# A ternary feed-forward layer with its GpSimd work moved to VectorE and ScalarE, and the projection before it begun in the attention

### What does this kernel compute?

```python
def layer_norm(x):                       # EPS = 1e-06
    return (x - mean(x)) / sqrt(var(x) + EPS)
def absmax_quant(x):                     # Q_B = 128
    gamma = max(abs(x), axis=-1)
    x_hat = clip(x * Q_B / gamma, -Q_B + EPS, Q_B - EPS)
    return x_hat * gamma / Q_B
def ternarize_weights(w):
    gamma = mean(abs(w))
    return sign(round(w / (gamma + EPS))) * gamma
def bitlinear(x, w):
    return einsum('bsd,od->bso', absmax_quant(layer_norm(x)), ternarize_weights(w))
# feed-forward: x + bitlinear(gelu(bitlinear(LN(x), w_fc)), w_proj)
#   w_fc is 2048 x 512, w_proj 512 x 2048
```

### What was edited?

The signs come from two operations over row pairs (128x1024): VectorE computes w / (gamma + eps) + 12582912, which rounds to an integer, and ScalarE takes Sign with a bias of -12582912. Both weights are done beside the projection and its last tiles. Centering moves to ScalarE (as mean minus x, the sign turned back in the scale), both clips to VectorE; the tiny operations of the scales are fewer. Four splits of the projection's input, the threshold and the first two value matrices move into the last attention units. The GpSimd stage of the feed-forward is gone. Cut to its core:

```diff
 def act_x(e):
-                if st % 4 == 3 and 0 <= st // 4 < 16:
+                if st % 3 == 2 and st // 3 < 16:
...
+                if st in (52, 54, 56, 58):
+                    ox_hi(e, (st - 52) // 2)
+            value_hi(e, 0)
+            value_hi(e, 1)
 def dve_x(e):
...
+                if st in (53, 55, 57, 59):
+                    ox_lo(e, (st - 53) // 2)
+            threshold(e)
+            value_lo(e, 0)
+            value_lo(e, 1)
-        def ternarize(e, m, c):
...
-            e.tensor_scalar(above[:, :], w_rows(raw, m, c), gam[:, m, 6:7], None, A.is_gt)
-            e.scalar_tensor_tensor(out=w_rows(ter, m, c), in0=w_rows(raw, m, c), scalar=gam[:, m, 7:8], in1=above[:, :],
-                                   op0=A.is_lt, op1=A.subtract)
-        def ternarize_pool(e, c):
...
+        def rounded(e, m, j):
+            e.wait_ge(*upon(f"sp_raw{m}{j}"))
+            e.tensor_scalar(w_pair(raw, m, j), w_pair(raw, m, j), gam[:, m, 6:7], MAGIC, A.mult, A.add)
+        def signs(e, m, j):
+            e.wait_ge(*upon("dve_round", m, j))
+            e.activation(w_pair(ter, m, j), w_pair(raw, m, j), ACT.Sign, bias=gam[:, m, 7:8], scale=1.0)
+        def sign_at(c):
+            return {**{2 + j: (0, j) for j in range(8)}, 10: (1, 7), **{11 + j: (1, j) for j in range(7)}}.get(c)
 def quant_center(e, t):
-            e.tensor_scalar(xz[t % 4][:, :], x[:, t, :], qmv[:, t % 4, 0:1], None, A.subtract)   # POOL
+            e.activation(xz[t % 4][:, :], x[:, t, :], ACT.Identity, bias=qmv[:, t % 4, 0:1], scale=-1.0)
-        def quant_clip(e, t):                                                                  # POOL
-            e.tensor_scalar(z, z, qrs[:, t % 4, 5:6], 128.0, A.mult, A.min)
-            e.tensor_scalar(z, z, -128.0, None, A.max)
+        def quant_scale(e, t):                                                                 # VectorE
...
+            e.tensor_scalar(z, z, qrs[:, k, 6:7], -1.0, A.mult, A.mult)
+            e.tensor_scalar(z, z, 128.0, -128.0, A.min, A.max)
...
 def dve_ox(e):
             for c in range(OX):
+                if c + 2 < OX:
+                    value_lo(e, c + 2)
+                if sign_at(c):
+                    rounded(e, *sign_at(c))
+                if c + 4 < OX:
+                    ox_lo(e, c + 4)
             for t in range(NT):
                 quant_sums(e, t)
+                if sign_at(OX + t):
+                    rounded(e, *sign_at(OX + t))
                 if t:
-                    quant_largest(e, t - 1)
+                    quant_scale(e, t - 1)
 def dve_ffn(e):
+            def scale(f):
+                k = f % 2
+                for h in range(2):
+                    e.wait_ge(*upon("act_f", "center", f, h))
+                    e.tensor_reduce(rs[:, k, 4 + h:5 + h], Gb[f % 3][:, 2 * h:2 * h + 2, :]..., AX.X, A.max, ...)
...
+                e.tensor_scalar(g_of(f), g_of(f), rs[:, k, 7:8], -1.0, A.mult, A.mult)
+                e.tensor_scalar(g_of(f), g_of(f), 128.0, -128.0, A.min, A.max)
...
-        def pool_ffn(e):
-            for c in range(DVE_TER1, 10):
-                ternarize_pool(e, c)
-            for t in range(NT):
-                e.tensor_scalar(g_, g_, rs[:, t % 2, 5:6], 128.0, A.mult, A.min)
-                e.tensor_scalar(g_, g_, -128.0, None, A.max)
-                for c in range(10 + 3 * t, min(13 + 3 * t, 16)):
-                    ternarize_pool(e, c)
```

More of the change, by code:

```diff
@@ L135, in build @@
         wgh = misc("wgh", [128, 2, 64], R)
+        mvl = misc("mvl", [P, 2, 2])
+        rsl = misc("rsl", [P, 2, 8])
         nmr = misc("nmr", [S, 4, 8], R)
@@ L161, in build @@
         PX = [at(f"PX{i}", [125, 2, 3, S], F, rSCR + 12032 + i * 2688) for i in range(2)]
-        VX = [at(f"VX{i}", [128, 2, D], R, rSCR + i * 4096) for i in range(4)]
+        VX = [at(f"VX{i}", [128, 2, D], R, rSCR + o) for i, o in enumerate((17408, 0, 4096, 8192))]
         wsum = [at(f"wsum{i}", [128, 1024], F, rXT + i * 4096) for i in range(4)]
@@ L968, in pe_x @@
                     last.then_inc(*done("pe_x", "pv", u))
+                if st == UX + 2:
+                    e.wait_ge(*upon("act_x", "exp", UX - 1))
+                    e.wait_ge(*upon("act_mag", 15))
+                    e.matmul(PS[:, 2, 0:16], C("ones"), gam[:, :, 8:16], start=True, stop=True).then_inc(*done("pe_thr"))
+                    value_of(e, 0)
+                    value_of(e, 1)
         def act_x(e):
@@ new lines, in ox_lo, with value_bank, value_of @@
+        def ox_lo(e, c):
+            e.wait_ge(*upon("act_ox", "hi", c))
+            e.tensor_tensor(ox_part(1, c), ox_src(c), ox_part(0, c).bitcast(F), A.subtract).then_inc(*done("dve_ox", "lo", c))
+        def value_bank(j):
+            return PS[:, j if j < 2 else 7, :]
+        def value_of(e, j):
+            k = first_ox + j
+            w = has_w(e, k)
+            if j == 2:
+                e.wait_ge(*upon("dve_x", "o", UX - 1))
+            elif j > 2:
+                e.wait_ge(*upon("dve_ox", "v", j - 1))
+            mm3(e, value_bank(j), w[:, 0, 0:128], w[:, 1, 0:128], w[:, 0, 128:640], w[:, 1, 128:640], True,
+                True).then_inc(*done("pe_ox", "v", j))
+            freed[k] = "pe_ox", "v", j
@@ new lines, in value_hi, with value_lo @@
+        def value_hi(e, j):
+            e.wait_ge(*upon("pe_ox", "v", j))
+            e.wait_ge(*(upon("pe_ox", "c", j - 4) if j > 3 else upon("pe_x", "tr", UX - 1)))
+            e.activation(VX[j % 4][:, 0, :], value_bank(j), ACT.Copy).then_inc(*done("act_ox", "v", j))
+        def value_lo(e, j):
+            e.wait_ge(*upon("act_ox", "v", j))
+            e.tensor_tensor(VX[j % 4][:, 1, :], value_bank(j), VX[j % 4][:, 0, :].bitcast(F),
+                            A.subtract).then_inc(*done("dve_ox", "v", j))
@@ L1033, in w_rows, with w_pair, threshold @@
         def w_rows(which, m, c):
             return which[m][0][:, c, :] if m == 0 or c < 14 else which[m][1][:, c - 14, :]
-        def dve_threshold(e):
+        def w_pair(which, m, j):
+            return which[m][0][:, 2 * j:2 * j + 2, :] if m == 0 or j < 7 else which[m][1][:, :, :]
+        def threshold(e):
             e.wait_ge(*upon("pe_thr"))
-            e.tensor_reduce(gam[:, :, 4], PS[:, 7, 0:16].rearrange("p (m q) -> p m q", m=2), AX.X, A.add).then_inc(*done("dve_thr", "sum"))
+            e.tensor_reduce(gam[:, :, 4], PS[:, 2, 0:16].rearrange("p (m q) -> p m q", m=2), AX.X, A.add).then_inc(*done("dve_thr", "sum"))
+            e.memset(gam[:, :, 7], -MAGIC).then_inc(*done("dve_thr", "magic"))
@@ L1056, in build @@
-        DVE_TER1 = 8
-        def ternarize_pool(e, c):
[L1059 to L1065, removed]
+            e.tensor_scalar(gam[:, :, 6], gam[:, :, 5], 1e-6, None, A.add).then_inc(*done("dve_thr", "eps"))
@@ new lines, in threshold @@
+            e.wait_ge(*upon("dve_thr", "eps"))
+            e.reciprocal(gam[:, :, 6], gam[:, :, 6]).then_inc(*done("dve_thr", "inv"))
+            e.wait_ge(*upon("dve_thr", "inv"))
+        def rounded(e, m, j):
+            e.wait_ge(*upon(f"sp_raw{m}{j}"))
+            e.tensor_scalar(w_pair(raw, m, j), w_pair(raw, m, j), gam[:, m, 6:7], MAGIC, A.mult, A.add).then_inc(*done("dve_round", m, j))
+        def signs(e, m, j):
+            e.wait_ge(*upon("dve_round", m, j))
+            e.activation(w_pair(ter, m, j), w_pair(raw, m, j), ACT.Sign, bias=gam[:, m, 7:8], scale=1.0).then_inc(*done("act_sign", m, j))
@@ L1077, in quant_sums, with quant_center @@
             e.wait_ge(*upon("dve_fq", "mv", t))
[L1078 to L1083, removed]
-            e.wait_ge(*upon("dve_fq", "max", t))
-            e.reciprocal(qrs[:, k, 5:6], qrs[:, k, 4:5]).then_inc(*done("dve_fq", "rm", t))
-            e.wait_ge(*upon("dve_fq", "rm", t))
-            e.tensor_scalar(qrs[:, k, 5:6], qrs[:, k, 5:6], 128.0, None, A.mult).then_inc(*done("dve_fq", "rm128", t))
+            e.tensor_scalar(qrs[:, k, 0:1], qmv[:, k, 1:2], 1.0 + 1e-6, 1e-11, A.mult, A.add).then_inc(*done("dve_fq", "var", t))
+        def quant_center(e, t):
+            e.wait_ge(*upon("dve_fq", "mv", t))
+            if t > 3:
+                e.wait_ge(*upon("pe_fq", t - 4))
+            e.activation(xz[t % 4][:, :], x[:, t, :], ACT.Identity, bias=qmv[:, t % 4, 0:1], scale=-1.0).then_inc(*done("act_fq", "z", t))
+        def quant_scale(e, t):
+            k, z = t % 4, xz[t % 4][:, :]
+            e.wait_ge(*upon("act_fq", "z", t))
+            e.tensor_reduce(qrs[:, k, 4:5], z, AX.X, A.max, apply_absolute_value=True).then_inc(*done("dve_fq", "max", t))
+            e.wait_ge(*upon("dve_fq", "max", t))
+            e.tensor_scalar(qrs[:, k, 5:6], qrs[:, k, 4:5], 1.0 / 128.0, None, A.mult).then_inc(*done("dve_fq", "step", t))
+            e.wait_ge(*upon("dve_fq", "step", t))
+            e.reciprocal(qrs[:, k, 6:7], qrs[:, k, 5:6]).then_inc(*done("dve_fq", "rstep", t))
+            e.wait_ge(*upon("dve_fq", "rstep", t))
```

(137 more changed lines are left out.)

114 lines of the change are left out of this document (24 added, 90 removed).

### What did one profiled run look like?

How to read it: one execution, slowest core, us unless ns; L and a number is a source line. 1 busy time by engine, 2 the same in 40 slices (tenths; PEclk the granted TensorE clock), 3 DMA queues, 4 the chain that set the end, 5 groups by cost and what they waited for, 6 DMA issues and landing times.

```text
span 1853.0 us, 24251 instructions
## 1 busy us (share of the span) xinstructions
PE 1670.4 (90%) x9652; PEld 1375.3 (74%) x9652; DVE 1089.7 (59%) x1829; ACT 705.4 (38%) x1207; POOL 663.6 (36%) x370
## 2 busy tenths in 40 slices
PE   5998999779999999974787999899878899999999
PEld 4897667568778887753576998687657788877887
DVE  5544564962277665687575765636476655555455
ACT  2112554212376664424351114623253433434342
POOL 2962442900000003599763763322241232222221
PEclk9998999979999999996898999999899999999999
DMA  4210003113231103500000110011000111111111
GB/s 127 69 58 1 2 2 107 42 41 111 67 103 45 46 12 123 188 12 0 1 0 1 58 52 29 11 46 33 19 19 29 40 46 52 57 46 40 57 55 43
DMA packets 28019, 87.48 MB, mean 47 GB/s; under 512 B 4090, under 2 KB 4090, under 8 KB 27655
## 3 DMA queue, kind: packets, MB, share of 16 engines
q1 hardware_dynamic: 27908, 85.94, 14.4%
HBM read 84.10 MB, written 1.84 MB: 46 GB/s over the span
## 4 chain that ended last, share of the span: by engine, by line
PE 73%; DVE 12%; ACT 6%; POOL 4%; issue 3%; DMA 2%; SPq 0%; ACTq 0%; DVEq 0%; POOLq 0%
PE PS L248 16%; PE PS L250 15%; PE PS L249 15%; PE PS L253 5%; PE PS L948 4%; PE PS L966 4%; PE PS L841 3%; PE PS L515 2%; PE PS L1284 1%; PE PS L1519 1%; DMA kvr<-in_ctxK 1%; ACT Sk L583 1%; DVE XT L675 1%; PE PS L1507 1%; ACT PT L575 1%
## 5 line engine op out<-in xcount | busy, mean ns | idle before, releaser
L294 POOL TENSOR_TENSOR HL<-stg,HL 128x1024 fp32r<-128x1024 f32 (+2 forms) x109 | 237.0, 2176 | 864.1 <-ACT HL L289 837.1
L248 PE MATMUL PS<-XT,HL 128*128 128x448 f32 x608 | 225.8, 371 | 10.7 <-DVE XT L331 8.4
L250 PE MATMUL PS<-XT,HL 128*128 128x448 f32 x608 | 224.1, 369 | 0.0
L249 PE MATMUL PS<-XT,HL 128*128 128x448 f32 x608 | 224.1, 369 | 0.0
L289 ACT ACTIVATE HL<-stg 128x1024 fp32r<-128x1024 f32 (+2 forms) x109 | 102.7, 945 | 308.2 <-PE PS L250 288.0
L248 PE MATMUL PS<-HL,XT 128*128 128x512 f32 (+1 forms) x380 | 141.1, 371 | 23.1 <-DVE XT L675 21.7
L249 PE MATMUL PS<-HL,XT 128*128 128x512 f32 (+1 forms) x380 | 137.9, 363 | 0.0
L250 PE MATMUL PS<-HL,XT 128*128 128x512 f32 (+1 forms) x380 | 137.7, 362 | 0.0
L248 PEld LDWEIGHTS PS<-XT,HL 128*128 128x128 f32 x608 | 115.4, 190 | 23.0 <-DVE XT L331 7.8
L249 PEld LDWEIGHTS PS<-XT,HL 128*128 128x128 f32 x608 | 115.5, 190 | 9.9
L250 PEld LDWEIGHTS PS<-XT,HL 128*128 128x128 f32 x608 | 115.3, 190 | 9.7
(11 more groups left out here) (296 smaller groups left out, 3943.7 us busy)
## 6 DMA issues: line engine op xcount, KB each, us to landing
stg<-in_wst SPq DMA_DIRECT2D x85, 512.0 KB, 3.5
stg<-in_wst SPq DMA_DIRECT2D x16, 352.0 KB, 3.1
stg<-in_wst SPq DMA_DIRECT2D x16, 320.0 KB, 3.1
wsum<-in_wfc SPq DMA_DIRECT2D x8, 512.0 KB, 4.6
wsum<-in_wpj SPq DMA_DIRECT2D x8, 512.0 KB, 3.6
raw<-in_wfc SPq DMA_DIRECT2D x8, 512.0 KB, 3.9
stg<-in_wst SPq DMA_DIRECT2D x16, 256.0 KB, 2.5
raw<-in_wpj SPq DMA_DIRECT2D x7, 512.0 KB, 4.8
```

Of the source, the lines that this page charges most:

```text
L248: e.matmul(out, lh, rh, start=start, stop=False)
L249: e.matmul(out, lh, rl, start=False, stop=False)
L250: return e.matmul(out, ll, rh, start=False, stop=stop)
L294: e.tensor_tensor(slot(k)[:, 1, 0:n], stg[k % NSTG][:, 0:n], slot(k)[:, 0, 0:n].bitcast(F), A.subtract).then_inc(*done("pool_w", k))
```

### What were the times without the change?

| | before |
|---|---|
| median of 3 runs | 1849.4 us (1849.09 to 1850.43) |
| profiled execution | 1854.74 us, span 1853.0 us |
| PE busy | 1670.4 us (90%) |
| DVE busy | 1089.7 us (59%) |
| ACT busy | 705.4 us (38%) |
| POOL busy | 663.6 us (36%) |
| chain that ended last | PE 73%, DVE 12%, ACT 6%, POOL 4% |

### What happened to the run time?

Run time went down by 2.3%.

| | before | changed |
|---|---|---|
| median | 1849.39 us (1849.09 to 1850.43) | 1806.51 us (1804.95 to 1807.74) |
| profiled execution | 1854.74 us, span 1853.0 us | 1806.95 us, span 1805.1 us |
| PE / DVE / ACT / POOL busy, us | 1670.4 / 1089.7 / 705.4 / 663.6 | 1662.6 / 1059.3 / 725.2 / 490.5 |

The ratio is 0.9767, with a 95% interval of 0.9750 to 0.9784: faster by 42.9 us, 2.3%.

A forecast was written before the change was run, and what follows sets the result against it. GpSimd was taken to pace the kernel where the change acts, holding TensorE's first down product. The terms, 37 + 2 + 5 - 3 = 41 us less, gave 1808 us, between 1795 and 1824.

The forecast's parts named there:

- The main step: Ahead of the first down product: GpSimd's queued clips and sign rows free it only at 890.95 us; without them near 854.
- The 37 us: First down product of the feed-forward: begins near 854 instead of 891 us, 37 us less.
- the early start: Projection started inside the attention: closes a gap of about 5 us before it; the added attention work costs 1 or 2.
- a step of 18.4 us: Full feed-forward steps: 18.4 instead of 19.30 us, with 4.4 us of clips on VectorE; 1 to 3 us less over four.
- VectorE held up beside GpSimd: Feed-forward step: VectorE's 128x1 scale takes 4.37 us, held up by GpSimd's 7.17 us pass; that wait goes.
- The strongest way to the other side: Feed-forward clips: VectorE's wide passes take 12.58 us a tile, not 4.4; time near 1866 us; chance of slower 0.03.

### Why was the prediction right, and which steps of it were not?

The forecast was 1808 us, between 1795 and 1824; measured were 1806.5 us. The main step held, though it was measured between two unlike moments; two other terms were wrong, and they cancelled by luck.

**The main cause: GpSimd did two jobs one behind the other.** The prediction said that GpSimd's clips and sign rows, in one queue, held the first down product until 890.95 us, and that it would begin near 854. The queue is right, and the product began at 850.80 us. From the projection's first residual add to the feed-forward's first took 107.6 us before and 67.7 after, 40 of the 47.9 us between the two profiled spans. That it was the joint queue is shown by putting work back into the changed kernel: with the feed-forward's clips alone back on GpSimd, in their old form, it took 1814.3 us, with the second weight's signs alone made as before 1814.6 us, and with both back 1844.5 us, against 1806.5 us as changed and 1850 us before. With both back TensorE waited 17.4 us again for the last sign row. The prediction did not see that either return alone is cheap, 8.5 and 6.5 us: 12.6 us of clips delay only the first tile, since a later tile's clips are needed two steps on, and without the clips GpSimd's last sign row was ready at 862.99 us, in time. What the signs alone cost came from the eight rows that VectorE makes itself, so that part of the cause is VectorE's queue and not GpSimd's.

**The 37 us compared two different moments.** The prediction took the 37 us from "near 854 instead of 891 us". At 891.09 us the kernel before did not begin the first down product, it went on with its last quarter, and the residual add followed 3.9 us later; three quarters had run from 865.53 us. In the changed kernel the residual add followed 9.6 us after the beginning. So the beginning came 14.7 us earlier, and the residual add 34.6 us earlier (894.96 to 860.37), though the projection before it had ended 5 us later. The prediction had right whom TensorE waited for, and wrong what waited.

**What was not put back.** GpSimd's centering and clips of the layer's input did not return in any of these variants, nor did the other small changes. With both of GpSimd's later jobs back and all of that kept, the ratio to the kernel before was 0.9977 (0.9955 to 0.9999). As the early start, a loss of about 8 us by the ratios, is in that kernel too, I estimate that the rest of the change was worth some 12 us, about what the shorter steps below show. Its shares were not measured one by one.

**The step that failed: the early start, booked as a gain of 5 us less its cost.** "Starting the projection inside the attention closes a gap of about 5 us before it." It did not. From the attention's first score product to the projection's first residual add took 287.0 us instead of 280.2; with the early start undone and the rest kept, the same stretch took 281.0 us, and the kernel 1799.5 us, ratio 0.9723 against 0.9767. Four of the 6 us lie in the attention. There a sum of magnitudes, moved one unit forward, waited 1.9 instead of 0.5 us for its load; what made the rest of the four was not tried. At the handover TensorE still waited 3.0 us for VectorE's and ScalarE's small work, then ran at a granted clock of half speed (1.2 GHz, a matmul each 0.43 instead of 0.23 us) for 5 us. The gap had been read as work to be moved. It was a chain of latencies across three engines, which moved along with it. The sum also took 3 us off where the prediction's text gave 1 or 2.

**The term that was mis-sized: a step of 18.4 us.** The prediction multiplied a 128x512 pass of 0.55 us by four and had 2.2 us for a 128x2048 pass. Measured were 1.29 and 1.23 us for the two clip passes. The changed kernel has both sizes: 0.49 us at 512 elements and 1.29 at 2048, so each further 512 cost 0.27 us, and about 0.2 us of a pass is fixed and doesn't grow. The reductions of the trace before, 0.68 us at 512 and 2.29 at 2048, do grow by 0.54 us each 512, so the two kinds don't scale alike. The Trainium skill, VectorE: DVE Perf Modes, section "The perf-mode tier table", gives 1227 ns for an fp32 tensor_scalar of 2048 elements in SBUF and 2293 ns for a tensor_tensor; this trace agrees with the first (1.23 us). VectorE then had room in the step, and TensorE's work alone filled 16.84 us of it. Five residual adds lay 68.1 instead of 79.7 us apart, 11.6 us less. The prediction booked 2 of them, and its own step of 18.4 instead of 19.3 us would have given 3.6 over four.

**Right in kind, wrong in place: VectorE held up beside GpSimd.** The 4.37 us of a 128x1 scale beside GpSimd's 7.17 us pass were read as a wait that goes with GpSimd's work. It is a wait beside that pass: in the kernel before, with GpSimd's pass written so that it took 2.0 us, the scale took 1.78 us and a step 16.85 us. But the step didn't need GpSimd gone, nor its pass short. With both of GpSimd's jobs back in the changed kernel, slow clips and all, a step still took 16.83 us. There the scale is one instruction that begins together with GpSimd's pass and takes 0.27 us; the residual add behind it waits for TensorE alone, and the hold falls on a later 128x512 pass (3.35 instead of 0.55 us) where there was slack. The Trainium skill, SBUF — State Buffer, section "Who interferes with whom", says that VectorE and GpSimd share a port pair, that a VectorE operation with two SBUF inputs contends for it with a GpSimd instruction that reads SBUF, and that one in a two-port mode blocks for the whole of a GpSimd instruction issued first. The long 128x512 pass ends 0.27 us after GpSimd's, which fits that; the 128x1 scale of the kernel before ended at 955.46 us, 2.6 us before GpSimd's pass at 958.04, so there the measurement shows a shorter hold.

**The rival that did not come.** The strongest way to the other side had VectorE's wide passes run at GpSimd's pace, 12.58 us a tile. They took 2.52 us.

**Why the total still fitted.** The early start was booked at 5 less 3 us and cost about 6; the steps were booked at 2 us and gave 11.6. These two misses are nearly as large as each other and of opposite sign, and that is luck: the forecast hit the total, not its terms. Another 1.5 us before the attention and 2.7 us behind the feed-forward, in code that the change doesn't touch, are about the 5 us by which the profiled spans differ more than the medians.

### What carries over to other kernels?

Count an engine's whole queue between two events that the bounding engine waits for: taking off either of two jobs may give most of the gain, and the second one then little. See too how much of the waiting work had already run: a chain of waits may name its last part only. Size a pass from two lengths of the same instruction, not by multiplying a short one. And before moving work off GpSimd, try its other forms: in the kernel before, two lines rewritten gave about 25 of the 43 us.

### What did the runs show of the hardware?

- GpSimd's time for a 128x2048 float32 tensor_scalar depends on its pair of operations: 7.17 us for multiply and minimum, 5.41 us for maximum alone, 1.99 us for multiply and multiply, 1.90 us for minimum and maximum. In the kernel with the fast forms the sign rows behind each pair followed at once and the kernel was 25 us shorter, so the short spans are real and not a matter of how the profile shows GpSimd. Why the forms differ was not tried.
- VectorE's waits beside GpSimd depend on the instruction, and on when it begins. Beside the same 7.17 us pass a 128x1 scalar_tensor_tensor begun 0.22 us after it took 4.37 us, a 128x512 tensor_scalar begun 4.27 us after it 3.18 us, and batch-norm statistics of 128x512 their usual 0.69 us. A 128x1 tensor_scalar that began at the same moment as the pass took 0.27 us; but one of the same size in the changed kernel, begun 0.35 us after a GpSimd tensor_tensor, took 1.21 us and ended with it (711.56 and 711.53 us). So a small tensor_scalar is not free of the hold.
- TensorE's granted clock over 838 to 891 us was 0.66 with 20.9 us of work in it and 0.97 with 49.3 us. The last quarter of the first down product, after an 18.1 us wait, ran at 0.47 us a matmul, one in a filled step at 0.23 us.
